# An exact-fp32 interaction tower on one core: one ring of two buffers for the whole products of both layers, and two of the eight gathers moved

## Chip, cores and metric

One core of one Trainium2 chip. The metric is the time of one execution on the device in microseconds; lower is better. The four compute engines (TensorE, VectorE, ScalarE, GpSimd) and SyncE, which issues DMAs, hand tiles to one another by semaphores that are written by hand.

## What is computed

The batch has 1024 rows. For each, 32 embeddings of 32 numbers are gathered from 32 tables, and a compressed interaction network of three layers runs over them, followed by a small dense network. In fp32 throughout:

```python
e = jnp.stack([tbl_0[ids[:, 0]], ..., tbl_31[ids[:, 31]]], axis=1)     # (1024, 32, 32)
h = x = e
for i, (W, b) in enumerate(((W0, b0), (W1, b1), (W2, b2))):             # 128, 128 and 1 outputs
    z = jnp.einsum('bhd,bmd,ohm->bod', h, x, W.reshape(O, H, F))
    z = jax.nn.relu(z + b[None, :, None])
    if i < 2:
        h, direct = z[:, :64, :], z[:, 64:, :]
    else:
        direct = z
    directs.append(direct)
z = jnp.sum(jnp.concatenate(directs, axis=1), axis=-1)                  # (1024, 129)
h = jnp.concatenate([z, dense_ctx], axis=1)                             # (1024, 145)
h = jnp.maximum(h @ W_top1 + b_top1, 0.0)                               # 512
h = jnp.maximum(h @ W_top2 + b_top2, 0.0)                               # 256
y = h @ W_top3                                                          # (1024, 1)
```

## The kernel before

The 1024 x 32 columns (batch row, embedding dimension) are cut into 32 chunks of 1024 columns. For each chunk the products h * x of a layer are made as tiles of 128 partitions by 1024 columns, two tiles to one instruction (a pair, 128 x 2048), and TensorE multiplies them by weights and adds up in PSUM. Layer 0 has two pairs, layer 1 has eight. Two pairs of layer 1 (`WHOLE1`) are multiplied as they are in fp32, in the slower form; the other six (`A10, A12, A20, A22, A30, A32`, the split products) are cut into a rounded high part (ScalarE, `prod_hi`) and the rest (`prod_lo`), for three fast matmuls each.

All engines run the same loop over chunks (`over_chunks`: four chunks written out, a hardware loop of four at a time, four written out), each with its own order of work in `step(c, u, group)`:

- VectorE: `products0` of chunk c+1 (two pairs), `split_rest16`, `layer2` of chunk c-2, A10, A12, `products1` of chunk c (two pairs), `sum_direct`, `product16`, A20, A22, the low part of A12, A30, A32, the low parts of A22 and A30. The `twice(...)` operand of `products0` and of the split products is in PSUM (`mlp_ps`, filled by ScalarE's `copy_roll` and `copy_x`); both operands of `products1`, `product16`, `split_rest16` and the low parts are in SBUF.
- GpSimd: the low part of A32 of the chunk before; seven of the eight gathers (indirect DMAs of 128 rows each) for chunk c+3; the low parts of A10 and A20 of chunk c; the eighth gather; now and then `make_rows`. Each low part also waits for a point in VectorE's order (`window`): A10's for `sum_direct`, A20's for the low part of A12, A32's for the low part of A30.
- TensorE: layer 0 of chunk c+1, first pair; A32 of the chunk before; layer 0 of chunk c+1, second pair; `layer0_pairs16`; layer 1 of chunk c, both whole pairs; `layer2_u`; A10, A12, A20, A22, A30 of chunk c.
- ScalarE: high parts, activations, and copies into `mlp_ps`. SyncE: the DMAs that store the gathered rows to DRAM, load them in other layouts (`x_roll`), and roll `h_roll`.

The whole products are counted by one pair of semaphores: VectorE raises `prod_ready`, TensorE raises `prod_used` when it has read a pair. `first0(c)` and `first1(c)` are the numbers of the first whole product of layer 0 and of layer 1 of chunk c: in mid-kernel `first0(c + 1)` is 4c + 2 and `first1(c)` is 4c + 4. The tile `prod` has room for two pairs (`RING`), `raw` for four (the split products), and the buffers of the whole products are set by hand:

```python
x_base1 = raw[:, RAW_SLOT[A20], 0, :]
pairs0 = prod[:, 0, :, :], raw[:, RAW_SLOT[A22], :, :]
pairs1 = prod[:, 0, :, :], prod[:, 1, :, :]
```

So layer 0's second pair borrows the slot of A22 in `raw`, and A22 waits until TensorE has read it. The waits of `products1` are, in mid-kernel, `prod_used >= first1(c) - 1` for its first pair and `prod_used >= first1(c) - 2` for its second.

Of the kernel before, what the change touches and what calls it, by code (L numbers as in the profile page):

```python
# [78 lines left out]
    return c * (PAIRS0 + WHOLE1) + PAIRS0 + (0 if is_last(c) else PAIRS0)  # L79


def used_before(c, r):

    return SPLIT1 * c + (-1, 0, -3, -2, 1, 2)[r]
# [39 lines left out]
    return sum(LO_PER_CHUNK + (0 if pool_makes_last_lo(k) else LO_EXTRA) for k in range(c)) + LO_ORDER[r]  # L124

def build_tower(nc, gather_ids, row_base, table, w0, w0_swapped, w1_whole, w1_split, w2, b0, b1, b2,
                dense_t, wt1a, wt1b, bt1, wt2, bt2, wt3, out):  # L130
    with ExitStack() as ctx:
# [52 lines left out]
        top_a = sb("top_a", [P, BATCH])  # L184
        top_b = x_base

        x_base1 = raw[:, RAW_SLOT[A20], 0, :]

        pairs0 = prod[:, 0, :, :], raw[:, RAW_SLOT[A22], :, :]
        pairs1 = prod[:, 0, :, :], prod[:, 1, :, :]  # L190
        early = raw[:, 0:2, :, :].rearrange("p s k (t n) -> p (s k t) n", n=P)
        w0_swap, w16_raw, w16_swap, w16_rest = [
            early[:, 4 * k:4 * k + n, :] for k, n in enumerate((ROLLS, QUADS // 2, QUADS // 2, QUADS // 2))]
# [146 lines left out]
        def _(pool):  # L340
# [46 lines left out]
            def step(c, u, group):  # L387
                if is_last(c):
                    pool.wait_ge(x_copied, CHUNKS - 2)
                    nc.gpsimd.memset(top_b[:, :], 0.0).then_inc(top_b_zeroed, 1)  # L390
                if not_first(c) and pool_makes_last_lo(c - 1 if isinstance(c, int) else c):
                    lo(c - 1, A32, lo_ready, lo_count(c - 1, A30), lo32_ready)
                ahead = UNROLL - 1
                more = not isinstance(c, int) or c + ahead < CHUNKS
                after = c + ahead, (u + ahead) % UNROLL, group if u == 0 else group + 1
                if more:
                    gather(*after, range(0, 7))
                if is_first(c):
                    lo(c, A10, prod_ready, first1(c) + WHOLE1, lo10_ready)
                else:  # L400
                    lo(c, A10, direct_summed, c, lo10_ready)
                lo(c, A20, lo_ready, lo_count(c, A12), lo20_ready)
                if more:
                    gather(*after, range(7, GATHERS))
                if u == 0 and (not isinstance(c, int) or c + UNROLL < CHUNKS):
                    make_rows(group + 1, 0, UNROLL - 1)
                if u == 2 and (not isinstance(c, int) or c + UNROLL < CHUNKS):
                    make_rows(group + 1, UNROLL - 1, UNROLL)
# [105 lines left out]
        def _(dve):  # L514
# [14 lines left out]
            def twice(ap):  # L529
                return ap.unsqueeze(1).to_broadcast([P, PAIR, CHUNK])  # L530

            def whole(to, in0, in1):

                nc.vector.tensor_tensor(to, in0, in1, ALU.mult).then_inc(prod_ready, 1)  # L534

            def product16(c, u, group):

# [6 lines left out]
            def products0(c, u, group):  # L544
                s = u % 2

                copied = not_first(c, 2)
                base = mlp_ps[:, :] if copied else x_base[:, :] if is_first(c) else x_base1
                if copied:
                    dve.wait_ge(x_copied, c - 1)  # L550
                else:
                    dve.wait_ge(x_base_loaded, (c + 1) * 16)
                if is_first(c):

                    dve.wait_ge(x_roll_loaded[s][0], 16)
                    nc.vector.tensor_tensor(prod[:, 0, 0, :], x_base[:, :], x_roll[:, s, 0, :], ALU.mult
                                            ).then_inc(first_tile_ready, 1)
                    dve.wait_ge(x_roll_loaded[s][1], 16)
                    nc.vector.tensor_tensor(prod[:, 0, 1, :], x_base[:, :], x_roll[:, s, 1, :], ALU.mult
                                            ).then_inc(prod_ready, 1)  # L560
                for k in range(1 if is_first(c) else 0, PAIRS0):
                    for b in range(k * PAIR, (k + 1) * PAIR):
                        dve.wait_ge(x_roll_loaded[s][b], (c - s + 2) * 8)
                    if k == 0:
                        wait(dve, prod_used, first0(c) - 1)
                    elif not_first(c, 2):
                        dve.wait_ge(lo_ready, lo_count(c - 2, A22))
                    elif not_first(c):
                        dve.wait_ge(prod_used, PAIRS0)
                    whole(pairs0[k], twice(base), x_roll[:, s, k * PAIR:(k + 1) * PAIR, :])  # L570

            def split_rest16(c):

# [5 lines left out]
            def split_product(c, u, r):  # L579
                s = u % 2  # L580
                a, k = divmod(r, PAIR)
                k *= PAIR

                dve.wait_ge(roll_copied[a], c + 1)
                if r == A30:
                    dve.wait_ge(lo10_ready, c + 1)
                elif r == A32:
                    dve.wait_ge(lo_ready, lo_count(c, A12))
                elif is_first(c):
                    dve.wait_ge(w1_ready, 1)  # L590
                    if r == A20:
                        dve.wait_ge(prod_ready, first0(c + 1) + PAIRS0)
                elif r == A12 and pool_makes_last_lo(c - 1 if isinstance(c, int) else c):
                    dve.wait_ge(lo32_ready, c)
                elif r == A20:
                    dve.wait_ge(lo20_ready, c)
                else:
                    dve.wait_ge(lo_ready, lo_count(c - 1, {A10: A30, A12: A32, A22: A22}[r]))
                if r == A22 and not is_last(c):
                    dve.wait_ge(prod_used, first0(c + 1) + PAIRS0)  # L600
                nc.vector.tensor_tensor(raw[:, RAW_SLOT[r], :, :], twice(mlp_ps[:, :]), x_roll[:, s, k:k + PAIR, :],  # L601
                                        ALU.mult).then_inc(raw_ready, 1)

# [31 lines left out]
            def products1(c, u):  # L635

                dve.wait_ge(h1_ready, 2 * (c + 1))
                for k in range(PAIRS0):
                    if k == 0:
                        dve.wait_ge(prod_used, first1(c) - 1)  # L640
                    elif not_first(c):
                        dve.wait_ge(prod_used, first1(c) - 2 if not is_last(c) else first1(c))
                    whole(pairs1[k], twice(h_roll[:, 0, :]),
                          x_roll[:, u % 2, k * PAIR:(k + 1) * PAIR, :])

            def later(c, u, group, n):
# [94 lines left out]
        def _(pe):  # L741
# [7 lines left out]
                    last = mm(ps[:, cols], weights, tile[:, cols], start=start, stop=stop)  # L749
                return last  # L750

            def whole(ps, n, pair, weights, start=False, stop=False):


                first = isinstance(n, int) and n == 0
                pe.wait_ge(first_tile_ready if first else prod_ready, 1 if first else n + 1)
                over_banks(ps, weights[:, 0, :], pair[:, 0, :], start=start)
                if first:
                    pe.wait_ge(prod_ready, 1)
                return over_banks(ps, weights[:, 1, :], pair[:, 1, :], stop=stop).then_inc(prod_used, 1)  # L760

            def split(ps, c, r, stop=False):

# [15 lines left out]
            def layer0(c, u, k):  # L779

                if k == 0:
                    wait(pe, h1_ready, 2 * c)
                    wait(pe, direct0_ready, c)
                whole(z0_ps, first0(c) + k, pairs0[k], w0_sb[:, k * PAIR:(k + 1) * PAIR, :], start=k == 0)

            def layer1(c, u, k):

                whole(z1_of(c), first1(c) + k, pairs1[k], w1_sb[:, k * PAIR:(k + 1) * PAIR, :], start=k == 0)

            def layer0_pairs16(c):  # L790

# [440 lines left out]
```

## Time and profile before

| | |
|---|---|
| time, median of 3 runs | 1125.57 us (1123.88 to 1130.33) |
| the profiled execution's own time | 1123.88 us |
| its span, first to last instruction | 1122.1 us |
| busy: TensorE / VectorE / GpSimd / ScalarE | 1074.2 / 1062.2 / 846.3 / 722.3 us |
| TensorE's mean granted clock | 0.991 |
| HBM read and written | 95.52 and 8.39 MB |

A busy share is time in which the engine has an instruction under way, also where that instruction is itself held up by another engine. The ends of matmuls are modelled. The rows of a timeline give the start (us from the start of the span), the duration, the engine, the line, the operation with what it writes and reads, how many like it were merged, and in brackets the idle time ahead and what ended it. A row of the windows view gives the stretch, its length, each engine's busy us (instructions), the granted clock as a share of 2.4 GHz, the DMA share and GB/s. A DVE row is VectorE, a POOL row GpSimd, a PE row TensorE.

### The profile page before, as it was taken

Reading aid. Unit: us, or ns where it says so; the run is one execution under the profiler, and the core shown is the slowest. Engines: PE = TensorE matmul, PEld = TensorE weight load, DVE = VectorE, ACT = ScalarE, POOL = GpSimd, SP = SyncE. Lnnn points to the kernel's source line nnn. Section 1 sums busy time; section 2 is a strip of 40 time slices with the busy share of each in tenths; the row PEclk is TensorE's granted clock in tenths of the full one; section 3 lists DMA queues with packets and bytes.
Section 4 is the critical chain, followed back from the end, with each engine's and each line's share of the span. In section 5 each row is a group of like instructions: output and inputs, shape, how many; then the busy total and the mean of one; then the engine's idle time right before and its main releaser. Section 6 shows DMA issues by size and latency. Waiting matters only on the chain.

```text
span 1122.1 us, 12243 instructions
## 1 busy us (share of the span) xinstructions
PE 1074.2 (96%) x3690; PEld 684.8 (61%) x3690; DVE 1062.2 (95%) x580; ACT 722.3 (64%) x613; POOL 846.3 (75%) x372
## 2 busy tenths in 40 slices
PE   2879999999999999999999999999999999999997
PEld 1356666666666666666666666666666666666665
DVE  1699999999999999999999999999999999999983
ACT  0167666666776666777666667766666776666755
POOL 6667888888788888878888887888888788753330
PEclk9889999999999999999999999999999999999999
DMA  6855444555544455554444555444455554444300
GB/s 183 226 159 169 121 147 135 169 177 153 168 131 146 129 164 177 153 166 132 145 141 151 176 170 155 138 136 143 147 176 175 154 147 133 149 134 134 96 1 0
DMA packets 73577, 162.98 MB, mean 145 GB/s; under 512 B 14785, under 2 KB 39874, under 8 KB 73554
## 3 DMA queue, kind: packets, MB, share of 16 engines
q1 hardware_dynamic: 53026, 148.09, 42.2%
q10 hardware_dynamic: 12336, 10.39, 2.9%
q0 software_dynamic: 8192, 4.21, 2.3%
q8 instruction: 11, 0.18, 0.1%
q14 instruction: 12, 0.10, 0.0%
HBM read 95.52 MB, written 8.39 MB: 93 GB/s over the span
## 4 chain that ended last, share of the span: by engine, by line
DVE 43%; issue 27%; PE 15%; DMA 7%; ACT 3%; POOL 2%; DVEq 1%; SPq 1%; ACTq 0%; POOLq 0%
DVE raw L601 18%; PE z_ps L743 14%; DVE prod L534 10%; DVE prod_lo L608 6%; DMA x_roll<-x_dram 5%; DVE top_a L624 3%; DVE raw L534 2%; DVE hi_lo L576 2%; ACT prod_hi L1003 2%; POOL prod_lo L384 2%; DMA x_dram<-gathered 1%; DVE h2x L617 1%; DVE raw L541 1%; ACT mlp_ps L1026 1%; SPq L482 1%
## 5 line engine op out<-in xcount | busy, mean ns | idle before, releaser
L384 POOL TENSOR_TENSOR prod_lo<-raw,prod_hi 128x2048 fp32r<-128x2048 f32 x94 | 433.5, 4612 | 160.8 <-DVE prod_lo L608 104.8
L1003 ACT CAST prod_hi<-raw 128x2048 fp32r<-128x2048 f32 x192 | 366.2, 1907 | 139.5 <-DVE raw L601 127.4
L371 POOL DMA_INDIRECT gathered<-in_table,rows_sb x256 | 391.1, 1528 | 69.7 <-issue 64.4
L601 DVE TENSOR_TENSOR raw<-mlp_ps,x_roll 128x2048 f32<-128x2048 f32 x192 | 430.2, 2281 | 0.3 <-ACT mlp_ps L1020 0.3
L743 PE MATMUL z_ps<-prod,w_sb 128*128 128x512 f32 x768 | 345.3, 600 | 7.6 <-DVE prod L534 5.5
L743 PE MATMUL z_ps<-prod_hi,w_hi 128*128 128x512 f32 x776 | 266.0, 423 | 15.3 <-POOL prod_lo L384 13.2
L743 PEld LDWEIGHTS z_ps<-prod,w_sb 128*128 128x128 f32 x768 | 147.2, 192 | 171.6 <-issue 162.6
L608 DVE TENSOR_TENSOR prod_lo<-raw,prod_hi 128x2048 fp32r<-128x2048 f32 x98 | 250.2, 2580 | 0.0
L743 PE MATMUL z_ps<-prod_lo,w_hi 128*128 128x512 f32 x776 | 245.4, 396 | 0.0
L743 PE MATMUL z_ps<-prod_hi,w_lo 128*128 128x512 f32 x776 | 245.4, 396 | 0.0
L1020 ACT COPY mlp_ps<-h_roll 128x1024 f32<-128x1024 f32 x96 | 97.6, 1016 | 167.9 <-DVE raw L534 166.2
L743 PEld LDWEIGHTS z_ps<-prod_hi,w_hi 128*128 128x128 f32 x776 | 143.6, 189 | 74.9 <-POOL prod_lo L384 25.9
L743 PEld LDWEIGHTS z_ps<-prod_hi,w_lo 128*128 128x128 f32 x776 | 146.2, 188 | 35.7
L743 PEld LDWEIGHTS z_ps<-prod_lo,w_hi 128*128 128x128 f32 x776 | 146.3, 189 | 35.4
L534 DVE TENSOR_TENSOR prod<-h_roll,x_roll 128x2048 f32<-128x2048 f32 x64 | 144.0, 2292 | 0.0
L743 PE MATMUL z_ps<-raw,w_sb 128*128 128x512 f32 x256 | 115.1, 592 | 1.1 <-DVE raw L534 1.1
L743 PEld LDWEIGHTS z_ps<-raw,w_sb 128*128 128x128 f32 x256 | 48.4, 189 | 51.1 <-issue 46.2
L969 ACT ACTIVATE h_roll<-z_ps,b_sb 64x1024 f32<-64x1024 f32 x64 | 70.9, 1108 | 7.4 <-PE z_ps L743 5.8
L534 DVE TENSOR_TENSOR raw<-mlp_ps,x_roll 128x2048 f32<-128x2048 f32 x30 | 68.5, 2284 | 2.3 <-DMA x_roll<-x_dram 1.6
L534 DVE TENSOR_TENSOR prod<-mlp_ps,x_roll 128x2048 f32<-128x2048 f32 x30 | 68.3, 2278 | 0.7 <-DMA x_roll<-x_dram 0.5
L986 ACT ACTIVATE h<-z_ps,b_sb 64x512 f32<-64x512 f32 x64 | 43.6, 681 | 21.5 <-PE z_ps L743 20.7
L624 DVE TENSOR_REDUCE top_a<-direct 128x1024 f32 (+1 forms) x32 | 38.8, 1212 | 0.0
(75 smaller groups left out, 422.7 us busy)
## 6 DMA issues: line engine op xcount, KB each, us to landing
x_roll<-x_dram SPq DMA_DIRECT2D x128, 512.0 KB, 5.4
x_base<-x_dram SPq DMA_DIRECT2D x31, 512.0 KB
h_roll<-h_roll SPq DMA_DIRECT2D x32, 448.0 KB, 3.5
h_roll<-h_roll SPq DMA_DIRECT2D x32, 384.0 KB, 4.4
h_roll<-h_roll SPq DMA_DIRECT2D x32, 320.0 KB, 4.5
x_dram<-gathered SPq DMA_DIRECT2D x64, 128.0 KB, 1.7
twice<-raw ACTq DMA_DIRECT2D x128, 64.0 KB, 2.1
h_roll<-h_roll SPq DMA_DIRECT2D x32, 192.0 KB, 4.9
```

The costliest lines, as they stand in the source:

```text
L371: nc.gpsimd.indirect_dma_start(gathered[:, u, g * DIM:(g + 1) * DIM], None, table, bass.IndirectOffsetOnAxis(ap=rows_sb[:, col:col + 1], a ...
L384: nc.gpsimd.tensor_tensor(prod_lo[:, LO_SLOT[r], :, :], raw[:, RAW_SLOT[r], :, :], prod_hi[:, HI_SLOT[r], :, :], ALU.subtract).then_inc(re ...
L534: nc.vector.tensor_tensor(to, in0, in1, ALU.mult).then_inc(prod_ready, 1)
L576: nc.vector.tensor_tensor(hi_lo16[rows, :], twice16[rows, :], hi_lo16[rows, :], ALU.subtract).then_inc(lo16_ready, 1)
L601: nc.vector.tensor_tensor(raw[:, RAW_SLOT[r], :, :], twice(mlp_ps[:, :]), x_roll[:, s, k:k + PAIR, :], ALU.mult).then_inc(raw_ready, 1)
L608: nc.vector.tensor_tensor(prod_lo[:, LO_SLOT[r], :, :], raw[:, RAW_SLOT[r], :, :], prod_hi[:, HI_SLOT[r], :, :], ALU.subtract).then_inc(lo ...
L624: nc.vector.tensor_reduce(sums[:, :, bass.ds(group * rows, rows)], direct[:, u % 2, :].rearrange("p (q r d) -> p q r d", q=QUADS, d=DIM), ...
L743: return nc.tensor.matmul(*args, **kw)
L969: nc.scalar.activation(h_roll[half * HID:(half + 1) * HID, 0, :], z0_ps[0:HID, :], ACT.Relu, bias=b0_sb[0:HID, :]).then_inc(h1_ready, 1)
L986: nc.scalar.activation(h2[half * HID:(half + 1) * HID, :], z1_of(c)[0:HID, half * BANK:(half + 1) * BANK], ACT.Relu, bias=b1_sb[0:HID, :]) ...
L1003: nc.scalar.copy(prod_hi[:, HI_SLOT[r], :, :], raw[:, RAW_SLOT[r], :, :]).then_inc(hi_ready, 1)
L1020: nc.scalar.copy(mlp_ps[:, :], h_roll[:, a, :]).then_inc(roll_copied[a - 1], 1)
```

## The change

The whole products of both layers go through `prod` as a ring of two: product n lies in slot n modulo 2, and VectorE waits for `prod_used >= n - 1` ahead of each. `raw` slot 3 is A22's alone (and, in the first chunks, `x_base1`'s). Two waits that the borrowed slot needed go away. On GpSimd the eight gathers stand as five ahead of the low part of A10, one between the low parts of A10 and A20, and two behind.

```diff
@@ -79,6 +79,16 @@
     return c * (PAIRS0 + WHOLE1) + PAIRS0 + (0 if is_last(c) else PAIRS0)
 
 
+def slot0(c, u):
+
+    return first0(c if isinstance(c, int) else u + UNROLL) % RING
+
+
+def slot1(c, u):
+
+    return first1(c if isinstance(c, int) else u + UNROLL) % RING
+
+
 def used_before(c, r):
 
     return SPLIT1 * c + (-1, 0, -3, -2, 1, 2)[r]
@@ -124,6 +134,7 @@
     return sum(LO_PER_CHUNK + (0 if pool_makes_last_lo(k) else LO_EXTRA) for k in range(c)) + LO_ORDER[r]
 
 
+assert UNROLL % RING == 0
 
 
 def build_tower(nc, gather_ids, row_base, table, w0, w0_swapped, w1_whole, w1_split, w2, b0, b1, b2,
@@ -184,10 +195,7 @@
         top_a = sb("top_a", [P, BATCH])
         top_b = x_base
 
-        x_base1 = raw[:, RAW_SLOT[A20], 0, :]
-
-        pairs0 = prod[:, 0, :, :], raw[:, RAW_SLOT[A22], :, :]
-        pairs1 = prod[:, 0, :, :], prod[:, 1, :, :]
+        x_base1 = raw[:, RAW_SLOT[A22], 0, :]
         early = raw[:, 0:2, :, :].rearrange("p s k (t n) -> p (s k t) n", n=P)
         w0_swap, w16_raw, w16_swap, w16_rest = [
             early[:, 4 * k:4 * k + n, :] for k, n in enumerate((ROLLS, QUADS // 2, QUADS // 2, QUADS // 2))]
@@ -394,14 +402,16 @@
                 more = not isinstance(c, int) or c + ahead < CHUNKS
                 after = c + ahead, (u + ahead) % UNROLL, group if u == 0 else group + 1
                 if more:
-                    gather(*after, range(0, 7))
+                    gather(*after, range(0, 5))
                 if is_first(c):
                     lo(c, A10, prod_ready, first1(c) + WHOLE1, lo10_ready)
                 else:
                     lo(c, A10, direct_summed, c, lo10_ready)
+                if more:
+                    gather(*after, range(5, 6))
                 lo(c, A20, lo_ready, lo_count(c, A12), lo20_ready)
                 if more:
-                    gather(*after, range(7, GATHERS))
+                    gather(*after, range(6, GATHERS))
                 if u == 0 and (not isinstance(c, int) or c + UNROLL < CHUNKS):
                     make_rows(group + 1, 0, UNROLL - 1)
                 if u == 2 and (not isinstance(c, int) or c + UNROLL < CHUNKS):
@@ -529,9 +539,10 @@
             def twice(ap):
                 return ap.unsqueeze(1).to_broadcast([P, PAIR, CHUNK])
 
-            def whole(to, in0, in1):
-
-                nc.vector.tensor_tensor(to, in0, in1, ALU.mult).then_inc(prod_ready, 1)
+            def whole(n, slot, in0, in1):
+
+                wait(dve, prod_used, n - RING + 1)
+                nc.vector.tensor_tensor(prod[:, slot % RING, :, :], in0, in1, ALU.mult).then_inc(prod_ready, 1)
 
             def product16(c, u, group):
 
@@ -561,13 +572,7 @@
                 for k in range(1 if is_first(c) else 0, PAIRS0):
                     for b in range(k * PAIR, (k + 1) * PAIR):
                         dve.wait_ge(x_roll_loaded[s][b], (c - s + 2) * 8)
-                    if k == 0:
-                        wait(dve, prod_used, first0(c) - 1)
-                    elif not_first(c, 2):
-                        dve.wait_ge(lo_ready, lo_count(c - 2, A22))
-                    elif not_first(c):
-                        dve.wait_ge(prod_used, PAIRS0)
-                    whole(pairs0[k], twice(base), x_roll[:, s, k * PAIR:(k + 1) * PAIR, :])
+                    whole(first0(c) + k, slot0(c, u) + k, twice(base), x_roll[:, s, k * PAIR:(k + 1) * PAIR, :])
 
             def split_rest16(c):
 
@@ -588,7 +593,7 @@
                     dve.wait_ge(lo_ready, lo_count(c, A12))
                 elif is_first(c):
                     dve.wait_ge(w1_ready, 1)
-                    if r == A20:
+                    if r == A22:
                         dve.wait_ge(prod_ready, first0(c + 1) + PAIRS0)
                 elif r == A12 and pool_makes_last_lo(c - 1 if isinstance(c, int) else c):
                     dve.wait_ge(lo32_ready, c)
@@ -596,8 +601,6 @@
                     dve.wait_ge(lo20_ready, c)
                 else:
                     dve.wait_ge(lo_ready, lo_count(c - 1, {A10: A30, A12: A32, A22: A22}[r]))
-                if r == A22 and not is_last(c):
-                    dve.wait_ge(prod_used, first0(c + 1) + PAIRS0)
                 nc.vector.tensor_tensor(raw[:, RAW_SLOT[r], :, :], twice(mlp_ps[:, :]), x_roll[:, s, k:k + PAIR, :],
                                         ALU.mult).then_inc(raw_ready, 1)
 
@@ -636,11 +639,7 @@
 
                 dve.wait_ge(h1_ready, 2 * (c + 1))
                 for k in range(PAIRS0):
-                    if k == 0:
-                        dve.wait_ge(prod_used, first1(c) - 1)
-                    elif not_first(c):
-                        dve.wait_ge(prod_used, first1(c) - 2 if not is_last(c) else first1(c))
-                    whole(pairs1[k], twice(h_roll[:, 0, :]),
+                    whole(first1(c) + k, slot1(c, u) + k, twice(h_roll[:, 0, :]),
                           x_roll[:, u % 2, k * PAIR:(k + 1) * PAIR, :])
 
             def later(c, u, group, n):
@@ -749,15 +748,15 @@
                     last = mm(ps[:, cols], weights, tile[:, cols], start=start, stop=stop)
                 return last
 
-            def whole(ps, n, pair, weights, start=False, stop=False):
+            def whole(ps, n, slot, weights, start=False, stop=False):
 
 
                 first = isinstance(n, int) and n == 0
                 pe.wait_ge(first_tile_ready if first else prod_ready, 1 if first else n + 1)
-                over_banks(ps, weights[:, 0, :], pair[:, 0, :], start=start)
+                over_banks(ps, weights[:, 0, :], prod[:, slot % RING, 0, :], start=start)
                 if first:
                     pe.wait_ge(prod_ready, 1)
-                return over_banks(ps, weights[:, 1, :], pair[:, 1, :], stop=stop).then_inc(prod_used, 1)
+                return over_banks(ps, weights[:, 1, :], prod[:, slot % RING, 1, :], stop=stop).then_inc(prod_used, 1)
 
             def split(ps, c, r, stop=False):
 
@@ -781,11 +780,11 @@
                 if k == 0:
                     wait(pe, h1_ready, 2 * c)
                     wait(pe, direct0_ready, c)
-                whole(z0_ps, first0(c) + k, pairs0[k], w0_sb[:, k * PAIR:(k + 1) * PAIR, :], start=k == 0)
+                whole(z0_ps, first0(c) + k, slot0(c, u) + k, w0_sb[:, k * PAIR:(k + 1) * PAIR, :], start=k == 0)
 
             def layer1(c, u, k):
 
-                whole(z1_of(c), first1(c) + k, pairs1[k], w1_sb[:, k * PAIR:(k + 1) * PAIR, :], start=k == 0)
+                whole(z1_of(c), first1(c) + k, slot1(c, u) + k, w1_sb[:, k * PAIR:(k + 1) * PAIR, :], start=k == 0)
 
             def layer0_pairs16(c):
 
```

## Rows read from the trace of the kernel before

**Rows 1.** Windows view, mid-kernel: busy PE, PEld, DVE, ACT, POOL; clock; DMA share, GB/s.
```profile
500.00:600.00 100.00, 99.29 (x344) 64.33 (x343) 99.47 (x54) 68.59 (x58) 82.38 (x36) 1.00 0.52 160
```

**Rows 2.** Timeline of VectorE, chunk 14, and the second `products1` pair of chunk 15.
```profile
516.13 2.28 DVE L534 TENSOR_TENSOR prod<-h_roll,x_roll 128x2048 f32<-128x2048 f32 x1
518.33 1.21 DVE L624 TENSOR_REDUCE top_a<-direct 128x1024 f32 x1
519.79 4.48 DVE L601 TENSOR_TENSOR raw<-mlp_ps,x_roll 128x2048 f32<-128x2048 f32 x2
524.19 2.28 DVE L608 TENSOR_TENSOR prod_lo<-raw,prod_hi 128x2048 fp32r<-128x2048 f32 x1
...
530.79 2.66 DVE L608 TENSOR_TENSOR prod_lo<-raw,prod_hi 128x2048 fp32r<-128x2048 f32 x1
...
540.41 0.69 DVE L576 TENSOR_TENSOR hi_lo<-twice,hi_lo 64x512 fp32r<-64x512 f32 x1
...
548.22 2.28 DVE L534 TENSOR_TENSOR prod<-h_roll,x_roll 128x2048 f32<-128x2048 f32 x1
```

**Rows 3.** Timeline of TensorE, chunk 14 into chunk 15.
```profile
513.88 3.59 PE L743 MATMUL z_ps<-raw,w_sb 128*128 128x512 f32 x8
...
525.32 0.82 PE L743 MATMUL z_ps<-prod_hi,w_hi 128*128 128x512 f32 x2
...
530.65 0.63 PE L743 MATMUL z_ps<-prod_hi,w_lo 128*128 128x512 f32 x2
531.36 0.73 PE L743 MATMUL z_ps<-prod_hi,w_hi 128*128 128x512 f32 x2
...
542.89 1.03 PE L743 MATMUL z_ps<-prod_hi,w_hi 128*128 128x512 f32 x2
...
546.10 3.59 PE L743 MATMUL z_ps<-raw,w_sb 128*128 128x512 f32 x8
```

**Rows 4.** Timeline of GpSimd, chunk 14.
```profile
519.72 4.58 POOL L384 TENSOR_TENSOR prod_lo<-raw,prod_hi 128x2048 fp32r<-128x2048 f32 x1 [0.48 <-ACT prod_hi L1003]
526.64 4.66 POOL L384 TENSOR_TENSOR prod_lo<-raw,prod_hi 128x2048 fp32r<-128x2048 f32 x1 [2.35 <-DVE prod_lo L608]
531.44 2.84 POOL L371 DMA_INDIRECT gathered<-in_table,rows_sb  x1
```

**Rows 5.** Timelines of GpSimd and VectorE, chunk 1; line 608's shortest, median and longest.
```profile
94.53 1.16 POOL L371 DMA_INDIRECT gathered<-in_table,rows_sb  x1 [0.30 <-issue]
95.71 4.55 POOL L384 TENSOR_TENSOR prod_lo<-raw,prod_hi 128x2048 fp32r<-128x2048 f32 x1
...
99.19 3.23 DVE L608 TENSOR_TENSOR prod_lo<-raw,prod_hi 128x2048 fp32r<-128x2048 f32 x1
...
L608 DVE TENSOR_TENSOR prod_lo<-raw,prod_hi x98: 2276/2606/3259, 67.5 to 1083.9; 128x2048 fp32r<-128x2048 f32 x98
```

**Rows 6.** Timelines of TensorE and VectorE: chunks 0, 1, 30 and 31.
```profile
48.94 3.60 PE L743 MATMUL z_ps<-raw,w_sb 128*128 128x512 f32 x8
51.74 2.29 DVE L534 TENSOR_TENSOR prod<-h_roll,x_roll 128x2048 f32<-128x2048 f32 x1
...
89.32 3.60 PE L743 MATMUL z_ps<-raw,w_sb 128*128 128x512 f32 x8
91.13 2.29 DVE L534 TENSOR_TENSOR prod<-h_roll,x_roll 128x2048 f32<-128x2048 f32 x1
...
1035.72 2.29 DVE L534 TENSOR_TENSOR prod<-h_roll,x_roll 128x2048 f32<-128x2048 f32 x1
...
1064.79 8.80 PE L743 MATMUL z_ps<-prod,w_sb 128*128 128x512 f32 x16 [2.00 <-DVE prod L534]
```

**Rows 7.** TensorE's timeline at two pauses; windows view behind the pause at 1064 us (TensorE alone).
```profile
74.57 0.74 PE L743 MATMUL z_ps<-prod_hi,w_hi 128*128 128x512 f32 x2 [1.69 <-POOL prod_lo L384]
...
1101.96 0.48 PE L743 MATMUL mlp_ps<-prod_hi,w_hi 128*128 128x512 f32 x1 [1.80 <-DVE prod_lo L714]
...
1064.80:1068.80 4.00, 4.00 (x6) 0.58 0.00 0
```

## Prediction

> **What bounds the kernel now.** I read the windows view first, a row per 100 us: VectorE 99.5 and TensorE 99.3 of 100 us, the granted clock at 1.00 [rows 1]. Neither share says which of the two sets the pace: TensorE's is modelled, and it may wait a little in each chunk. So I took the timeline of one chunk in the middle, number 14, on each of the three engines, and followed who is early and who is late.
>
> The names: P0a and P0b are the two layer-0 products of chunk c+1, P1a and P1b the two whole layer-1 products of chunk c (all L534); A10 to A32 are the six split products (L601), "rest" their low part on VectorE (L608), lo10, lo20 and lo32 the low parts on GpSimd (L384). L0a, L0b, L1 are TensorE's matmuls on P0a, P0b and P1a/b.
>
> VectorE runs without a gap: P1b starts at 516.13, its counterpart one chunk later at 548.22, 32.09 us on [rows 2]. TensorE runs behind it. It is still on L0b from 513.88 to 517.47 when P1b starts [rows 3]: it reads P0b 1.34 us past the point where VectorE begins to write P1b. In the kernel before that does no harm, since P0b lies in slot 3 of `raw` and P1b in `prod[1]`. TensorE has one short wait in the chunk: at A20 it starts at 531.36, right behind lo20, which ends at 531.30 [rows 3, 4]. GpSimd started lo20 0.17 us after VectorE's rest of A12 ended (526.47), having been idle 2.35 us for it.
>
> There is a second state of a chunk, as at 94 us: the seventh gather runs to 95.69, so lo10 starts at 95.71, 3.5 us ahead of VectorE's rest of A12 where it should be 4.5 (519.72 to 524.19 in the chunk above), and VectorE's rest of A12, which would take 2.28, takes 3.23 us because it cannot end until 2.2 us after lo10 has [rows 5]. 18 of the 98 rests are such ones, so VectorE loses 18 x 0.96 = 17 us to them. Over 29 chunks P1b goes from 91.13 to 1035.72 [rows 6]: 32.57 us a chunk, a mixture of both states.
>
> **The change part by part.**
>
> Removed: P0b's wait for the rest of A22 of the chunk before, and A22's wait for L0b. VectorE has no idle time at either [rows 2], both conditions are met by its own earlier work or by TensorE about 4 us before. Worth 0. The swap of `x_base1` from slot A20 to slot A22 moves one wait of chunk 0 from A20 to A22; VectorE itself made what it waits for: 0.
>
> Added: both products of a layer go through the same two slots of `prod`. P0a and P0b ask for the L1 of the chunk before, which TensorE has left when it starts A10 (525.32), over 8 us before the next P0a, which comes behind the rest of A22 (533.45) [rows 2, 3]: 0. P1a asks for L0a, as before. P1b of chunk c asks `prod_used >= first1(c)`, that is, for L0b of chunk c+1, where before it asked only for the L1 of the chunk before. This is the 1.34 us above: P1b cannot start at 516.13, only after 517.47. Everything on VectorE stands behind it: the sum, product16, A20, A22 and the rest of A12. Behind the rest of A12 stands lo20 on GpSimd, and behind lo20 stands TensorE's A20, and TensorE goes from there to the next L0b without a pause. So the wait closes a ring, and each chunk must take at least one turn of it:
>
> - P1b start to end of the rest of A12: 526.47 - 516.13 = 10.34 [rows 2]
> - to the start of lo20: 0.17, or longer with a gather in between (next)
> - lo20: 4.66, and 0.06 until TensorE starts A20 [rows 3, 4]
> - A20, A22, A30, L0a, A32, L0b's start: 546.10 - 531.36 = 14.74; L0b: 3.59 [rows 3]
> - waking VectorE: 0.1, an estimate between the 0.06 and 0.17 just named.
>
> That is 33.66 us. It is longer than the 32.57 of now, so the delay isn't absorbed: it returns every chunk.
>
> Moved: two of the eight gathers. Before, seven stand ahead of lo10 and one behind lo20; after, five ahead of lo10, one between lo10 and lo20, two behind lo20. With five, lo10 isn't late any more and the 17 us are given back to VectorE, but VectorE then waits for the ring anyway, so this is worth 0 to the end. The one in between is not free. lo10 starts 0.18 us after the sum ends (519.54) and ends at 524.30, while VectorE's rest of A12 has been waiting since 524.19 [rows 2, 4]. The gather follows at about 524.45, next to that rest. The same meeting stands in the trace before, one step later: the gather behind lo20 starts at 531.44 beside the rest of A22, which runs to 533.45, and takes 2.84 us, to 534.28: 0.83 us past the end of the rest [rows 2, 4]. Then the sixth gather ends 0.83 us after the rest of A12, and lo20 starts 0.02 behind it (95.69 to 95.71 in [rows 5]): 0.85 in place of 0.17. Bounds: 0.17 if the gather finishes beside the rest, 0.85 if it is blocked as its neighbour is; I take 0.85, from the nearest row. The ring is then 33.66 + 0.68 = **34.34 us**.
>
> The Trainium skill (SBUF — State Buffer, section Who interferes with whom) says a `tensor_tensor` with both inputs in SBUF shuts out only GpSimd work that reads SBUF, and infers that descriptor generation is left alone. By this rule the gather would not be blocked by the rest, the ring would stay at 33.66 and the total at the second rival's time. The trace speaks against it with the 2.84 us above.
>
> The two gathers behind lo20 meet two rests and end about 0.83 us after the second: lo32 starts some 1.5 us later than now and ends near 26 us after P1b's start. TensorE wants it for A32 at 27 (L0a and A32's start: 542.89 - 531.36 = 11.5 after A20 begins, which is 15.9 after P1b's start) [rows 3]. Covered by about 1 us. It also meets `split_rest16` (540.41, both inputs in SBUF) and holds that for about 1.2 us, and the later lo20 holds the rest of A22 for 0.7. VectorE's own need becomes 32.09 + 1.9 = 34.0 us: covered, but by only 0.3 us. So VectorE will be seen waiting some tenths at P1b, not 1.3.
>
> **The sum.** Chunk 0: L0b ends at 52.54, P1b stood at 51.74, so it moves 0.9 (with the 0.1). Chunk 1: L0b ends at 92.92 and moves by the same 0.9: P1b at 93.92 in place of 91.13 [rows 6]. Then 28 turns with gathers (chunks 1 to 28), 28 x 34.34 = 961.5, and one without (29): P1b of chunk 30 at 1089.1 in place of 1035.72, 53.4 later. The tail stays as it is: TensorE waits 2.00 us for VectorE at 1064.79 [rows 6], so VectorE leads there, and chunk 31 has no L0b to wait for. The profiled execution took 1123.88 us itself (span 1122.1, 1.8 around it), which gives 1177.3; the median of the runs is 1.7 higher: **1179 us**, 4.7% slower.
>
> **The rivals.**
>
> *The gather is not blocked.* 29 turns of 33.66 from 93.92: P1b of chunk 30 at 1070.1, 34.4 later, 1160 us. For it: the rule above. Against it: 2.84 us. 0.14.
>
> *TensorE's clock falls in the pauses.* In the ring TensorE waits about 0.4 us for lo10 (8.17 after P1b's start, A10 now starts 525.32 - 517.47 = 7.85 after L0b) and about 1.7 for lo20: A12's last matmuls end at 531.28, that is 13.8 after L0b, 14.2 with the 0.4; lo20 lets it go at 15.9. The granted clock stayed at 2.4 GHz after a pause of 1.69 us and fell to 1.2 GHz after 1.80 and 2.00 [rows 6, 7]. At the fall, 4.0 us ran at a mean of 0.58: 1.7 us lost. In all 29 chunks that is 49 us (1228), in none 0; I take none, as 1.69 is nearest. A rival with half the chunks: 1204 us. 0.16.
>
> *Faster.* The added wait never holds, because L0b is in truth read out before P1b starts. Then VectorE bounds, lo10 is never late, and the 17 us come back: 1108 us. It decides once L0b ends at or before 516.13, 1.34 us earlier than the trace has it, where the ends of matmuls are modelled. Against it: L0b's eight matmul records take 3.59 us, so the last begins about 513.88 + 7 x 0.45 = 517.0, after P1b's start. Even if it ended with its start, the ring would be 33.9. 0.04.
>
> *No change:* the ring at 32.6. It would need 1.7 us less; I see no row. 0.02.
>
> **How the numbers follow.** The likeliest case, a ring of 34.1 to 34.6 us, has 0.64 and its own range is 1172 to 1187. Range 1157 to 1204: from the unblocked gather to falls of the clock in half of the chunks. Anything within 0.5% (5.6 us) is what the measurement can't tell from no change: same 0.02, faster 0.04, slower 0.94.
>
> **What would show each step.** Right: VectorE idle ahead of the second `prod<-h_roll` product, released by TensorE, in about 30 chunks (0.3 to 0.8 us each); P1b to P1b 34.3 us; the gather ahead of lo20 2.5 to 2.9 us long and lo20 starting 0.85 after the rest of A12; no rest of A12 of 3.2 us; TensorE waiting 1.5 to 1.9 us at A20 for GpSimd with the clock at 1.00. Wrong: lo20 0.17 after the rest (second case); granted clock under 1.00 in mid-kernel (third); no idle before P1b (fourth). If VectorE is never idle and yet a chunk takes over 34.3 us, the holds by GpSimd cost more than I count.

## The result and the profile after

The changed kernel takes 1176.62 us (median of 4 runs, 1174.98 to 1177.8) against 1126.72 for the kernel before (median of 4, one more than in the table of the kernel before): a ratio of 1.0441, with a 95% interval of 1.0405 to 1.0476. The forecast was 1179 us, a ratio of 1.047.

The same stretch of the windows view, to lay beside [rows 1] (stretch, length, busy PE, PEld, DVE, ACT, POOL, granted clock, DMA):

```profile
500.00:600.00 100.00, 94.98 (x331) 60.14 (x330) 97.16 (x52) 65.89 (x55) 83.55 (x33) 1.00 0.45 143
```

TensorE lost 4.3 of 100 us, VectorE only 2.3, and part of what VectorE calls busy is time in which GpSimd holds it. Chunk 14 of the changed kernel, VectorE, to lay beside [rows 2]:

```profile
535.88 2.28 DVE L545 TENSOR_TENSOR prod<-h_roll,x_roll 128x2048 f32<-128x2048 f32 x1
539.14 2.29 DVE L545 TENSOR_TENSOR prod<-h_roll,x_roll 128x2048 f32<-128x2048 f32 x1 [0.98 <-PE z_ps L742]
541.35 1.21 DVE L627 TENSOR_REDUCE top_a<-direct 128x1024 f32 x1
542.48 0.41 DVE L552 TENSOR_TENSOR raw<-gathered,x_part 128x256 f32<-128x256 f32 x1
542.81 4.48 DVE L604 TENSOR_TENSOR raw<-mlp_ps,x_roll 128x2048 f32<-128x2048 f32 x2
547.21 2.28 DVE L611 TENSOR_TENSOR prod_lo<-raw,prod_hi 128x2048 fp32r<-128x2048 f32 x1
549.41 4.48 DVE L604 TENSOR_TENSOR raw<-mlp_ps,x_roll 128x2048 f32<-128x2048 f32 x2
553.81 5.51 DVE L611 TENSOR_TENSOR prod_lo<-raw,prod_hi 128x2048 fp32r<-128x2048 f32 x2
...
564.07 1.42 DVE L581 TENSOR_TENSOR hi_lo<-twice,hi_lo 64x512 fp32r<-64x512 f32 x1
...
573.39 2.29 DVE L545 TENSOR_TENSOR prod<-h_roll,x_roll 128x2048 f32<-128x2048 f32 x1 [0.86 <-PE z_ps L742]
```

P1b (the second `prod<-h_roll`) now waits 0.98 us for TensorE, and the next P1b comes 573.39 - 539.14 = 34.25 us later. From its start to the end of the rest of A12 it is 549.49 - 539.14 = 10.35 us, as before. The rests of A22 and A30 behind it take 5.51 us together, 0.65 longer than before:

```profile
530.79 4.86 DVE L608 TENSOR_TENSOR prod_lo<-raw,prod_hi 128x2048 fp32r<-128x2048 f32 x2
```

`split_rest16` takes 1.42 against 0.69 [rows 2]. The rest of A22 begins while GpSimd is at lo20 and ends 2.2 us behind it, `split_rest16` begins while it is at lo32 and ends 0.6 us behind it: both are held.

GpSimd and TensorE in the same chunk, to lay beside [rows 3, 4]:

```profile
542.74 4.57 POOL L392 TENSOR_TENSOR prod_lo<-raw,prod_hi 128x2048 fp32r<-128x2048 f32 x1 [3.76 <-DVE top_a L627]
547.46 2.87 POOL L379 DMA_INDIRECT gathered<-in_table,rows_sb  x1
550.35 4.61 POOL L392 TENSOR_TENSOR prod_lo<-raw,prod_hi 128x2048 fp32r<-128x2048 f32 x1
```

```profile
539.41 7.03 PE L742 MATMUL z_ps<-prod,w_sb 128*128 128x512 f32 x16
...
555.01 0.74 PE L742 MATMUL z_ps<-prod_hi,w_hi 128*128 128x512 f32 x2 [1.77 <-POOL prod_lo L392]
...
569.76 3.60 PE L742 MATMUL z_ps<-prod,w_sb 128*128 128x512 f32 x8
```

The gather between lo10 and lo20 starts beside the rest of A12 (547.21 to 549.49) and ends at 550.33, 0.84 us behind it; lo20 starts 0.02 later (0.84 to 0.86 behind the rest in all of chunks 1 to 28), ends at 554.96, and TensorE starts A20 at 555.01 after a pause of 1.77 us. L0b runs from 569.76 to 573.36, and P1b starts at 573.39. The ring can be read from these rows: 10.35 + 0.86 + 4.61 + 0.05 + 14.75 + 3.60 + 0.03 = 34.25 us.

Over the whole run, the whole products of layer 1 (number; shortest, median, longest in ns; first and last start), then what ended the idle time ahead of the instructions on `prod` (us in total, times), and line 611, which answers to line 608 in [rows 5]:

```profile
L545 DVE TENSOR_TENSOR prod<-h_roll,x_roll x64: 2276/2286/2293, 49.5 to 1116.7; 128x2048 f32<-128x2048 f32 x64
...
  PE z_ps L742: 31.6, 32
```

```profile
L611 DVE TENSOR_TENSOR prod_lo<-raw,prod_hi x98: 2275/2279/3312, 68.6 to 1136.1; 128x2048 fp32r<-128x2048 f32 x98
```

The longest rests here are those of A22 behind the later lo20, 3.3 us in chunks 1 to 28; in chunks 0 to 29 none of A12 is over 2.3 us, so the lateness of lo10 is gone, as forecast.

P1b of chunks 1 and 30, to lay beside [rows 6]:

```profile
94.10 2.29 DVE L545 TENSOR_TENSOR prod<-h_roll,x_roll 128x2048 f32<-128x2048 f32 x1 [1.20 <-PE z_ps L742]
...
1087.85 2.29 DVE L545 TENSOR_TENSOR prod<-h_roll,x_roll 128x2048 f32<-128x2048 f32 x1 [1.67 <-PE z_ps L742]
```

### The profile page after: what moved, and what is told of

It is laid out like the page before. It is cut to its first block, busy times and chain, and to the rows that moved or that the text cites. A ratio compares the mean times of both kernels' runs of the same rounds, so it can differ in the third digit from the quotient of the medians.

```text
span 1172.6 us, 12278 instructions
## 1 busy us (share of the span) xinstructions
PE 1082.9 (92%) x3690; PEld 683.0 (58%) x3690; DVE 1085.5 (93%) x580; ACT 721.5 (62%) x613; POOL 884.4 (75%) x372
## 4 chain that ended last, share of the span: by engine, by line
PE 41%; issue 18%; POOL 17%; DVE 12%; ACT 9%; DMA 2%; POOLq 1%; DVEq 1%; ACTq 0%; SPq 0%
PE z_ps L742 41%; POOL prod_lo L392 12%; POOL gathered L379 5%; DVE raw L604 5%; ACT prod_hi L1002 4%; DVE top_a L627 3%; DVE prod L545 2%; ACT mlp_ps L1019 2%; ACT direct L989 1%; DVE prod_lo L611 1%; ACT h L985 1%; DMA x_roll<-x_dram 1%; DMA gathered<-in_table,rows_sb 1%; DVE hi_lo L581 0%; POOLq L311 0%
## 5 line engine op out<-in xcount | busy, mean ns | idle before, releaser
L379 POOL DMA_INDIRECT gathered<-in_table,rows_sb x256 | 448.0, 1750 | 65.8 <-issue 62.4
L742 PE MATMUL z_ps<-prod,w_sb 128*128 128x512 f32 x1024 | 460.2, 598 | 7.6 <-DVE prod L545 7.6
L604 DVE TENSOR_TENSOR raw<-mlp_ps,x_roll 128x2048 f32<-128x2048 f32 x192 | 429.9, 2280 | 0.1
L742 PEld LDWEIGHTS z_ps<-prod,w_sb 128*128 128x128 f32 x1024 | 195.7, 191 | 221.1 <-issue 207.8
L545 DVE TENSOR_TENSOR prod<-mlp_ps,x_roll 128x2048 f32<-128x2048 f32 x60 | 134.4, 2276 | 0.6 <-issue 0.6
L968 ACT ACTIVATE h_roll<-z_ps,b_sb 64x1024 f32<-64x1024 f32 x64 | 70.9, 1108 | 13.8 <-PE z_ps L742 8.0
L581 DVE TENSOR_TENSOR hi_lo<-twice,hi_lo 64x512 fp32r<-64x512 f32 x32 | 47.8, 1495 | 1.2 <-ACT hi_lo L1043 0.2
L975 ACT ACTIVATE direct<-z_ps,b_sb 64x1024 f32<-64x1024 f32 x32 | 35.7, 1115 | 0.8
L1043 ACT CAST hi_lo<-twice 128x512 fp32r<-128x512 f32 x32 | 19.6, 614 | 26.7 <-DMA twice<-raw 26.7
```

Source lines behind the costliest of these rows:

```text
L379: nc.gpsimd.indirect_dma_start(gathered[:, u, g * DIM:(g + 1) * DIM], None, table, bass.IndirectOffsetOnAxis(ap=rows_sb[:, col:col + 1], a ...
L545: nc.vector.tensor_tensor(prod[:, slot % RING, :, :], in0, in1, ALU.mult).then_inc(prod_ready, 1)
L581: nc.vector.tensor_tensor(hi_lo16[rows, :], twice16[rows, :], hi_lo16[rows, :], ALU.subtract).then_inc(lo16_ready, 1)
L742: return nc.tensor.matmul(*args, **kw)
L968: nc.scalar.activation(h_roll[half * HID:(half + 1) * HID, 0, :], z0_ps[0:HID, :], ACT.Relu, bias=b0_sb[0:HID, :]).then_inc(h1_ready, 1)
```

## Experiments

Each ratio is that of the kernel named to the kernel before, on the same chip, with its 95% interval. "A chunk" is the mean distance from one P1b to the next, from chunk 1 to chunk 29, in the profiled execution (32.58 us in the kernel before, 34.29 in the changed one).

**The wait alone.** On the kernel before:

```diff
-                        dve.wait_ge(prod_used, first1(c) - 2 if not is_last(c) else first1(c))
+                        dve.wait_ge(prod_used, first1(c))
```

> The kernel before with one wait made stronger: the second whole product of layer 1 (P1b) waits for prod_used >= first1(c), as in the changed kernel; buffers and gathers as before. Theory (the wait closes a ring VectorE, GpSimd, TensorE, VectorE): P1b to P1b 33.6 us, with lo20 starting 0.17 after the rest of A12, and about 1158 us. Rival (the time went into the gathers and their meetings with VectorE, the wait only shows as idle time): no more than 1135 us. A third: with seven gathers ahead of lo10 it stays late in many chunks, a rest of A12 of 3.2 us lies on the ring, and it comes to 34.5 us a chunk and 1180.

Measured: 1152.79 us, ratio 1.0259 (1.0241 to 1.0278), 33.58 us a chunk. What the instructions on `prod` waited for, then line 608, then lo20 of chunk 15 in GpSimd's timeline:

```profile
  PE z_ps L743: 47.0, 30
```

```profile
L608 DVE TENSOR_TENSOR prod_lo<-raw,prod_hi x98: 2276/2283/2659, 68.2 to 1115.6; 128x2048 fp32r<-128x2048 f32 x98
```

```profile
574.24 4.62 POOL L384 TENSOR_TENSOR prod_lo<-raw,prod_hi 128x2048 fp32r<-128x2048 f32 x1 [2.35 <-DVE prod_lo L608]
```

VectorE waits 30 times, 1.57 us each. The ring without a gather in it (33.66 forecast) is there to 0.1 us, and the rival, in which the wait costs next to nothing, falls. The total is 5 us under the 1158 expected: 2.6 of these are the kernel before, faster on this chip (1123.01 against 1125.57), and 1.7 the tail (see the step on it below). The longest rest is 2.66: the 0.96 us of the late chunks are gone though seven gathers still stand ahead of lo10, because the wait itself gives GpSimd the time for them. In chunk 15 it is idle for 2.95 us ahead of lo10. The third expectation falls.

**The gathers alone.** The kernel before with `range(0, 5)`, `range(5, 6)` ahead of lo20 and `range(6, GATHERS)` behind it.

> The kernel before with only the gathers moved (five, one, two); buffers and waits as before. Theory: no ring holds P1b, so VectorE sets the pace. It gets back the 0.96 us of the late chunks but is held at the rest of A22 (0.65 more) and at split_rest16 (0.9 more), 33.2 to 33.4 us a chunk in place of 32.57: about 1147 us, no idle time ahead of P1b. Rival (the moved gathers only give back what lo10's lateness cost): 1108 us. Rival (they cost their full 0.68 us a chunk behind the rest of A12 even without the wait): the time of 34.2 us a chunk, 1175.

Measured: 1140.47 us, 1.016 (1.0141 to 1.0178), 33.25 us a chunk. VectorE never waits for TensorE at P1b. Its low parts (line 610) and `split_rest16` (line 578):

```profile
L610 DVE TENSOR_TENSOR prod_lo<-raw,prod_hi x98: 2276/2285/3352, 65.2 to 1100.4; 128x2048 fp32r<-128x2048 f32 x98
```

```profile
L578 DVE TENSOR_TENSOR hi_lo<-twice,hi_lo x32: 687/1590/1775, 32.9 to 1044.3; 64x512 fp32r<-64x512 f32 x32
```

Before, `split_rest16` had a median of 0.75 us; now it is 1.59. The moved gathers win back the late chunks and lose more to the two holds, so the first rival (1108 us) falls. The gather between lo10 and lo20 is blocked here too, with lo20 0.84 to 0.86 us behind the rest of A12, but no wait carries that round to VectorE, so the second rival (1175 us) falls as well. A chunk takes what was expected; the total is under the 1147 expected, as the kernel before is 2.6 us faster on this chip, P1b of chunk 1 comes 1.7 us earlier, and the turn of chunk 29, where no gather is left, takes 31.84 us. Each half of the change makes the kernel slower by itself, in different ways: the wait through the ring, the gathers through VectorE's holds.

**The ring with the gathers as before.** The changed kernel with seven gathers ahead of lo10, none between, one behind.

> The changed kernel with the gathers as before (seven, none, one). Theory (the buffers themselves cost nothing, the added wait is the whole of it): the same as the wait alone, 33.58 us a chunk, a ratio to the kernel before of 1.026. Rival (the separate slot for A22 or the shared slots change something more): a ratio off from 1.026 by over 0.005.

Measured: 1153.39 us, 1.0254 (1.023 to 1.0277), 33.58 us a chunk: the same as the wait alone. The shared slots and the free slot of A22 are worth nothing that can be measured. Against this kernel the changed one has 0.71 us a chunk more: 0.66 for the gather in the ring (34.24 against 33.58 in 27 of 28 chunks; forecast 0.68), the rest from one chunk in which the granted clock fell.

**No gather in the ring, three behind lo20.** On the changed kernel:

```diff
-                if more:
-                    gather(*after, range(5, 6))
                 lo(c, A20, lo_ready, lo_count(c, A12), lo20_ready)
                 if more:
-                    gather(*after, range(6, GATHERS))
+                    gather(*after, range(5, GATHERS))
```

> The changed kernel with no gather between lo10 and lo20 and three behind lo20. Theory: lo20 starts 0.17 after the rest of A12 again, the ring falls to 33.6; but lo32 ends 1.2 us later against split_rest16, which VectorE pays for: 33.6 to 34.1 us a chunk, 1158 to 1172 us, with little or no idle time at P1b. Rival (the gather between cost nothing): no change, 1177 us, with lo20 starting as late as before.

Measured: 1157.63 us, 1.0312 (1.0293 to 1.0331), 33.77 us a chunk; lo20 starts 0.17 us behind the rest of A12 again, and the rival (no change, 1177) falls. VectorE's `split_rest16`:

```profile
L579 DVE TENSOR_TENSOR hi_lo<-twice,hi_lo x32: 689/2626/2965, 33.8 to 1061.4; 64x512 fp32r<-64x512 f32 x32
```

With 1.9 us of hold VectorE needs a little more than the ring and leads again; of the 30 waits at P1b in chunks 1 to 30 one is left, at chunk 30.

**Two gathers in the ring.** The changed kernel with `range(5, 7)` between lo10 and lo20 and `range(7, GATHERS)` behind.

> The changed kernel with two gathers between lo10 and lo20 and one behind. Theory: the second of the two isn't blocked and adds 0.94 + 0.30 us to the ring: 35.5 us a chunk, 1212 us if the granted clock holds. TensorE's pause at A20 grows to 3.0 us; pauses of 1.80 and more were followed by a fall of the clock before, so a fall in most chunks adds up to 1.7 us each: 1260 us. Rival (the gathers lie beside other waits): 1177 us.

Measured: 1237.88 us, 1.1016 (1.0993 to 1.104). GpSimd's timeline and TensorE's of chunk 15, one of those without a fall of the clock, and the windows view of 100 us:

```profile
613.85 2.87 POOL L379 DMA_INDIRECT gathered<-in_table,rows_sb  x1
617.03 0.94 POOL L379 DMA_INDIRECT gathered<-in_table,rows_sb  x1 [0.30 <-PE z_ps L742]
617.98 4.59 POOL L392 TENSOR_TENSOR prod_lo<-raw,prod_hi 128x2048 fp32r<-128x2048 f32 x1
```

```profile
622.62 0.73 PE L742 MATMUL z_ps<-prod_hi,w_hi 128*128 128x512 f32 x2 [3.00 <-POOL prod_lo L392]
```

```profile
500.00:600.00 100.00, 91.33 (x312) 59.10 (x311) 95.21 (x48) 58.98 (x49) 81.88 (x34) 0.97 0.48 149
```

The second gather lies beside A20 and A22 on VectorE, whose `twice(...)` operand is in PSUM, and takes 0.94; lo20 starts 2.1 us behind the rest of A12. Of the 28 chunks from 1 to 28, 8 take 35.45 us, as expected for a clock that holds, and 20 take 37.0: in those the granted clock fell to 1.2 GHz behind the pause at A20 and cost 1.55 us. So the result lies halfway between the two numbers expected.

**L0b ahead of A32 in TensorE's order.** The changed kernel:

```diff
             if not is_last(c):
                 layer0(*after, 0)
+            if not is_last(c):
+                layer0(*after, 1)
             if not_first(c) and pool_makes_last_lo(c - 1 if isinstance(c, int) else c):
                 split(z1_ps, c - 1, A32, stop=True)
             if not is_last(c):
-                layer0(*after, 1)
                 layer0_pairs16(c + 1)
```

> The changed kernel with L0b ahead of the A32 of the chunk before in TensorE's order, so that P1b is released 2.8 us sooner. Theory: P1b is free, but A32 ends where L0b ended, ScalarE's three activations behind it (2.5 us) release VectorE's sum, which stood 2.2 us behind P1b, and lo10, lo20 and A20 stand behind the sum: a second ring of 34.2 to 34.5 us a chunk, a ratio of 1.04 to 1.05, with VectorE idle ahead of the sum and not ahead of P1b. Rival (the ring at P1b is the only one): VectorE sets 33.2 us a chunk as with the gathers moved alone, a ratio of 1.016.

Measured: 1211.02 us, 1.0785 (1.0765 to 1.0805), 35.46 us a chunk. Who waited for whom:

```profile
DVE top_a L627 <- ACT direct L990: 62.6, 30, 3.1
PE z_ps L742 <- ACT direct L990: 56.5, 24, 2.4
```

P1b is free and the sum waits 30 times, as expected, but the price is larger. A32 is the last writer of `z1_ps` before ScalarE reads it. TensorE has only the short `layer0_pairs16` left between it and L1, which needs `z1_ps` empty, and pauses:

```profile
594.33 7.13 PE L742 MATMUL z_ps<-prod,w_sb 128*128 128x512 f32 x16 [2.33 <-ACT direct L990]
```

In the changed kernel L0b covers ScalarE's reading. Here TensorE has such a pause of 2.2 to 2.4 us in each of chunks 1 to 28 and, from one to the next, waits nowhere else for more than 0.15 us. So the ring of the expectation, through lo20, is not what binds: TensorE's own work and this pause are, 34.6 us in the shortest chunks, and falls of the granted clock in 11 of the 28 come on top (mean clock of the execution 0.976). That pause was in neither expectation.

**Other orders on the kernel before.** First six gathers ahead of lo10 and two behind lo20:

> The kernel before with six gathers ahead of lo10 and two behind lo20. Theory: lo10 is never late and no rest of A12 takes 3.2 us, but the second gather behind lo20 moves lo32 and with it split_rest16, which VectorE pays for with 0.8 to 1.0 us in every chunk: 32.7 us a chunk, a ratio of 1.000 to 1.005. Rival (lateness of lo10 is all that VectorE loses to GpSimd): 31.9 us a chunk, a ratio of 0.983.

Measured: 1123.1 us, 0.9982 (0.997 to 0.9995), 32.59 us a chunk, just under what was expected. From P1b of chunk 1 to that of chunk 30 the rests take 16.8 us less in all and `split_rest16` 18.2 us more: the two effects cancel. Next, with `split_rest16` moved behind A12:

> As the one with six, none and two gathers, and split_rest16 moved behind A12 in VectorE's order, where lo32 has long ended. Theory: both holds are gone, VectorE needs 31.9 us a chunk: a ratio of 0.98 to 0.985, faster than both kernels. Rival (TensorE, nearly full, sets 32.3 us or more): a ratio of 0.993 or more, with VectorE idle somewhere.

Measured: 1129.75 us, 1.0032 (1.0014 to 1.0051). The theory falls. The ratio is where the rival has it, but VectorE is idle for ScalarE and not for TensorE; its longest wait in total:

```profile
DVE raw L601 <- ACT mlp_ps L1021: 25.3, 30, 1.1
```

`split_rest16` was not only held; it also covered ScalarE's copy into `mlp_ps` (1.02 us), for which A10 now waits 0.84 us. The same move with the gathers as before:

> The kernel before with split_rest16 moved behind A12 alone, gathers as before. Theory: only the small hold of split_rest16 goes (a mean of 0.79 us against 0.69), lo10 stays late in half of the chunks or more: a ratio of 0.995 to 1.000. Rival (the order on VectorE is the main thing): below 0.99.

Measured: 1130.29 us, 1.0048 (1.0027 to 1.0069), with the same wait of A10, 25.4 us in all. Against the expectation lo10 is late in no chunk (no rest of A12 over 2.3 us in chunks 0 to 29): as with the added wait, VectorE's idle time leaves GpSimd the time for its gathers (it waits for the sum 31 times, against 6 before), and costs more than the late chunks did. The last two leave `split_rest16` in front of A10 and put layer2's product, which reads PSUM, in front of it:

```diff
                     products0(*later(c, u, group, 1))
-                    split_rest16(c + 1)
                 if not_first(c, 2):
                     layer2(*later(c, u, group, -2))
+                if not is_last(c):
+                    split_rest16(c + 1)
```

> The kernel before with six gathers ahead of lo10 and two behind lo20, and on VectorE the product of layer2 ahead of split_rest16 (it was behind). Theory: split_rest16 can't end before lo32 has, about 0.65 us behind it, so the 0.4 us of layer2 in front of it are hidden in that hold, and ScalarE's copy into mlp_ps (1.02 us) stays covered by the two: 32.15 us a chunk in place of 32.5, a ratio of 0.985 to 0.990. Rival (TensorE, at over 99% by the profile, sets the pace now): 0.995 or more.

Measured, with the gathers at six, none, two: 1115.14 us, 0.9938 (0.992 to 0.9955), 32.28 us a chunk. This is the lowest time of all, 0.6% under the kernel before. `split_rest16` (median 1.42 us with that order of gathers alone) is down to:

```profile
L576 DVE TENSOR_TENSOR hi_lo<-twice,hi_lo x32: 689/1160/1450, 33.5 to 1020.1; 64x512 fp32r<-64x512 f32 x32
```

> The kernel before with the product of layer2 ahead of split_rest16 alone, gathers as before. Theory: split_rest16 was held by 0.1 us on average, so no more than that is hidden, and lo10 stays late in half of the chunks: a ratio of 0.995 to 1.000. Rival (the order alone is the gain): as low as with the gathers moved too.

Measured: 1116.21 us, 0.9946 (0.9933 to 0.9958), 32.40 us a chunk. The first gain is smaller than expected (0.985 to 0.990) and the second a little larger (0.995 to 1.000), and the two intervals overlap: the order of the two products does about as much alone, which is this run's rival. In its profiled execution, the slowest of the six, the stretch from P1b of chunk 1 to that of chunk 30 is 5.2 us shorter than before. `split_rest16` is never held there (0.69 us each time) and takes 3.1 us less in all; the rests take 1.9 us less, as 16 chunks are late in place of 18. Smaller differences cancel. Whether the number of late chunks has to do with the order, one profiled execution does not show.

## The prediction, step by step

- **The wait closes a ring: right.** With the wait alone a turn is 33.58 us (forecast 33.66); in the changed kernel it is 34.24 in nearly every chunk (34.34). The excess lies in two terms: waking VectorE is 0.03 (573.36 to 573.39) and not 0.1, and lo20 took 4.61 and not 4.66.
- **The gather in the ring is blocked: right.** 2.87 us, lo20 0.86 behind the rest of A12; 0.66 us a chunk between two kernels that differ only in where the gathers stand. What the Trainium skill (SBUF — State Buffer, section Who interferes with whom) infers, that descriptor generation beside a `tensor_tensor` goes on, doesn't hold for these gathers, which also read their row numbers from SBUF (`rows_sb`); whether that is why, no run shows. The prediction gives "the second rival's time" for the unblocked gather; it is the first of its list, 1160 us. In the kernel with two gathers in the ring the second, beside a product that reads PSUM, took 0.94.
- **lo10 is no longer late, worth nothing to the end: right,** but for a reason more. I put it down to the two moved gathers. The wait alone removes the lateness too.
- **Buffers and removed waits worth 0: right** (1.0254 against 1.0259).
- **VectorE's own need: too high.** I had 34.0 us; the gathers alone run at 33.25. I counted 1.2 us for the hold of `split_rest16` and it came to 0.7 to 1.1, and I started from the 32.09 of chunk 14, where most other chunks of the kernel before in which lo10 isn't late take 31.83. So P1b waits 0.8 to 1.0 us in most chunks, not 0.3 to 0.8.
- **TensorE held 0.4 us at A10, then 1.7 at A20: right,** though the profile shows next to no idle time at A10, since the ends of matmuls are modelled. From the start of the group ahead to the start of A10 it is 0.68 us before and 1.10 after, where lo10 ends at 547.31; the pause at A20 is 1.75 to 1.80 in all but six of chunks 1 to 28, and 1.33 to 1.36 in these:

```profile
524.64 1.03 PE L743 MATMUL u_ps<-h,w_sb 128*128 128x256 f32 x4
```

```profile
546.27 1.03 PE L742 MATMUL u_ps<-h,w_sb 128*128 128x256 f32 x4
547.37 0.73 PE L742 MATMUL z_ps<-prod_hi,w_hi 128*128 128x512 f32 x2
```

- **No fall of the clock: nearly.** One in 28 chunks, at 727.7, which makes chunk 19 1.55 us longer. That one and the next point cancel, by luck.
- **The tail stays: off by 1.6 us.** From P1b of chunk 30 to the end it took 84.7 us in place of 86.4. The kernel before has two falls of the granted clock there while TensorE still works, behind the pauses of 2.00 us [rows 6] and of 1.80 us [rows 7]; the changed one has only the first. It is the second that the time goes with: the kernel with six, none, two gathers has only the first and a tail of 84.7, the one with layer2's product ahead alone only the second and 86.2, and with the wait alone there is none and it is 84.7. The prediction took the tail over whole and did not ask whether its falls would return.
- **The start:** P1b of chunk 1 at 94.10 (93.92), of chunk 30 at 1087.85 (1089.1).

## To carry to other kernels

When an engine that looks full is made to wait for one that runs behind it, follow the wait round until it comes back to its start: if the turn is longer than the present period, the delay isn't absorbed once but paid every time, and each thing queued in the turn, down to one gather of GpSimd's between two of its low parts, is paid with it. Cutting the turn pays only down to what the engines need by themselves: with no gather in the ring VectorE's held instructions led at 33.77 us, where the ring alone would have given 33.58. Before an instruction that seems to stand in a bad place is moved, look at what it covers: `split_rest16` hid a copy of ScalarE's, L0b hid ScalarE's reading of `z1_ps`.

## What the runs showed of the hardware

A gather that starts beside a VectorE product with both operands in SBUF ends about 0.83 us after that product, however long that makes it: 2.87 us in place of 0.94 ahead of lo20. In the kernel before, beside P1a (which ends at 516.21) and P1b (518.41) of chunk 14:

```profile
514.64 2.39 POOL L371 DMA_INDIRECT gathered<-in_table,rows_sb  x1 [0.30 <-issue]
517.34 1.90 POOL L371 DMA_INDIRECT gathered<-in_table,rows_sb  x1 [0.30 <-issue]
```

One beside a product with an operand in PSUM takes 0.94.

The same pause of TensorE does not always cost the clock. In the changed kernel the pauses at A20 were 1.75 to 1.80 us in 22 of 28 chunks, and the clock fell behind one of them. TensorE's timeline there, and the windows view (TensorE's granted clock is the number behind the five engines):

```profile
726.23 0.73 PE L742 MATMUL z_ps<-prod_hi,w_hi 128*128 128x512 f32 x2 [1.79 <-POOL prod_lo L392]
```

```profile
711.00:725.00 14.00, 13.39 (x44) 7.84 (x42) 14.00 (x8) 11.56 (x8) 10.88 (x3) 1.00 0.54 143
727.80:731.10 3.30, 3.30 (x9) 2.56 (x8) 3.30 (x3) 1.02 (x3) 3.00 (x2) 0.50 0.80 316
731.20:745.00 13.80, 13.80 (x49) 8.99 (x48) 12.36 (x7) 5.08 (x5) 11.84 (x7) 1.00 0.24 73
```

It ran at 1.2 GHz from 727.8 to 731.1 and at 2.4 GHz on both sides. With pauses of 2.6 to 3.0 us (two gathers in the ring) it fell in 20 of 28 chunks, with pauses of 2.2 to 2.4 us (L0b ahead of A32) in 11 of 28.
